# Deformable convolution: the four corners of an item weighed by two engines and summed in one VectorE instruction

## The chip, the cores and the metric

One core of one Trainium2 chip. The metric is the device time of one execution in microseconds, the median of three runs. The core has five engines that matter here: TensorE (PE), VectorE (DVE), ScalarE (ACT), GpSimd (POOL) and SyncE (SP). Each works through its own list of instructions in order; they meet at semaphores. SBUF is the working memory, PSUM the memory that TensorE writes.

## The reference

The input is x with 4 images, 128 channels and 48 by 48 positions, float32. Two layers with residuals are computed; the change touches the first alone, a deformable 3 by 3 convolution over the group-normalised x:

```python
om = conv(gn(x), w_offset, padding=1) + b_offset      # 27 numbers per position
dy, dx, mask = om[:, 0:18:2], om[:, 1:18:2], sigmoid(om[:, 18:])
py, px = dy + grid_y, dx + grid_x                      # per position and tap
def corner(yi, xi, wgt):                               # 0 outside the image
    return img[:, yi, xi] * wgt
col = (corner(y0, x0, (1-ly)*(1-lx)) + corner(y0, x0+1, (1-ly)*lx)
       + corner(y0+1, x0, ly*(1-lx)) + corner(y0+1, x0+1, ly*lx)) * mask
out = einsum(col, w_conv) + b_conv                     # then batch norm, relu, + x
```

So each of 9216 positions needs, for each of 9 taps, four rows of 128 channels from places that the data decide, weighted and added.

## The kernel before

**Tiles and loops.** The positions are cut into 24 chunks of 384 (`ALL`), each of three tiles of 128 positions (`TILES`). A chunk has 27 units (tap, tile), and they are worked off in items: in the inner chunks one tap with its three tiles, so nine items of three units; the first and last chunk (`BY_TILE`) go tile by tile, three taps to an item. A unit lies with its 128 positions on the partitions and 4 corners of 128 channels along them, in the buffer `g`, which has one place for each of the 27 units.

**An item's path.** GpSimd issues one indirect DMA for each unit (L348): 128 indices from `idx` fetch 128 rows of a table whose rows hold all four corners. ScalarE multiplies corner 0 of each unit by its weight into a PSUM buffer `PA` (`scale_item`, L604; two buffers, so it waits until VectorE is done with the item two before). VectorE (`lerp_item`, L817) makes nine instructions of 128 elements: for q = 1, 2 and 3 and each unit, corner times weight plus what `PA` holds, into `PA` for q = 1 and 2 and into `acc` (SBUF, five buffers) for q = 3. Between the three steps it waits for its own semaphore `lerped`. TensorE turns the three tiles (`turn_item`, L452, semaphore `turned`), ScalarE copies them to `cols` (`copy_cols`, L585, `copied`), and TensorE multiplies them by the tap's weights into the chunk's output bank (`conv_item`, L441, `conved`), one or two items later.

**The ring.** GpSimd issues an item's gathers when the item four before it has been turned (`LEAD`, L346) and when the place in `g` was used up in the chunk before (L343).

**Per chunk besides.** In chunk c VectorE computes positions, indices and weights for chunk c+1 (`indices`, L748 to L792) behind item 2: some 16 instructions of 27 to 54 elements per partition, the last of them four weights `wt` (L785, L787) and `vsum` (L792). It also takes one statistics instruction over the output of the chunk before (L802). TensorE makes the next offsets (L401) and turns small tiles; ScalarE copies and takes the sigmoid. Once per image (three times) VectorE runs the next image's statistics (L744) and a short chain for its scale.

**Behind the loop** come the batch norm, the relu, the second group norm and the second convolution, from about 990 us on; the change doesn't touch them. PSUM has eight banks: OMT, VU, TP0, TP1, CO0, CO1, PA0, PA1; the second layer uses all eight.

## Time and profile before

| | us |
|---|---|
| median of three runs | 1117.89 (1115.09 to 1125.02) |
| the profiled execution | 1114.17 |
| its span, first to last instruction | 1112.3 |

In the rows a time stands as start and duration, both in us from the span's start, or as busy time and mean in ns; in square brackets stands how long the engine was idle before and what ended that. "issue" means that the profile shows nothing that was waited for; "remote" a releaser that it doesn't know.

### The profile page before, as it was taken

Reading aid. Unit: us, or ns where it says so; the run is one execution under the profiler, and the core shown is the slowest. Engines: PE = TensorE matmul, PEld = TensorE weight load, DVE = VectorE, ACT = ScalarE, POOL = GpSimd, SP = SyncE. Lnnn points to the kernel's source line nnn. Section 1 sums busy time; section 2 is a strip of 40 time slices with the busy share of each in tenths; the row PEclk is TensorE's granted clock in tenths of the full one; section 3 lists DMA queues with packets and bytes.
Section 4 is the critical chain, followed back from the end, with each engine's and each line's share of the span. In section 5 each row is a group of like instructions: output and inputs, shape, how many; then the busy total and the mean of one; then the engine's idle time right before and its main releaser. Section 6 shows DMA issues by size and latency. Waiting matters only on the chain.

```text
span 1112.3 us, 10757 instructions
## 1 busy us (share of the span) xinstructions
PE 729.5 (66%) x2380; PEld 350.3 (31%) x2380; DVE 717.2 (64%) x2662; ACT 376.2 (34%) x1026; POOL 668.1 (60%) x731
## 2 busy tenths in 40 slices
PE   7567656656566666665666755756565664577998
PEld 5232222222222222322222322322222222266776
DVE  3567667567558567666667767666665765766664
ACT  3333334333333334333333335333333333333230
POOL 4655665666665666666656666566656665635462
PEclk9777676878577678778668777966966876658999
DMA  7655665565565566666656656566556565640111
GB/s 291 179 157 165 171 179 159 168 191 171 170 189 146 171 180 174 168 188 176 187 161 177 189 171 191 154 189 191 170 167 190 165 188 158 189 123 11 54 54 54
DMA packets 55972, 181.51 MB, mean 163 GB/s; under 512 B 10980, under 2 KB 11492, under 8 KB 55524
## 3 DMA queue, kind: packets, MB, share of 16 engines
q0 software_dynamic: 51840, 169.91, 53.1%
q1 hardware_dynamic: 3780, 10.32, 2.5%
q10 hardware_dynamic: 288, 0.59, 0.1%
q8 instruction: 20, 0.33, 0.1%
q14 instruction: 44, 0.36, 0.1%
HBM read 176.06 MB, written 4.72 MB: 163 GB/s over the span
## 4 chain that ended last, share of the span: by engine, by line
DVE 33%; issue 18%; PE 16%; another core or an unknown queue 11%; POOL 11%; DMA 9%; ACT 3%; DVEq 0%; POOLq 0%; SPq 0%; ACTq 0%
DVE PA L817 18%; POOL g L348 11%; DMA g<-corner_table,idx 8%; DVE acc L817 8%; PE TP L452 3%; PE TP L524 2%; PE PA L524 2%; PE CO L524 2%; PE OMT L401 2%; ACT PA L604 2%; PE CO L441 2%; PE OMT L524 1%; PE VU L524 1%; DVE low L760 0%
## 5 line engine op out<-in xcount | busy, mean ns | idle before, releaser
L348 POOL DMA_INDIRECT g<-corner_table,idx x648 | 612.7, 946 | 374.4 <-issue 167.1
L817 DVE SCALAR_TENSOR_TENSOR PA<-g,wt,PA 128x128 f32<-128x128 f32 x1296 | 376.4, 351 | 273.1 <-ACT PA L604 100.0
L452 PE MATMUL TP<-ident,acc 128*128 128x128 f32 x648 | 148.5, 351 | 354.2 <-issue 150.4
L604 ACT ACTIVATE PA<-g,wt 128x128 f32<-128x128 f32 x648 | 204.5, 356 | 400.6 <-DMA g<-corner_table,idx 205.6
L452 PEld LDWEIGHTS TP<-ident,acc 128*128 128x128 f32 x648 | 85.3, 172 | 508.7 <-issue 320.4
L441 PE MATMUL CO<-cols,wcs 128*128 128x384 f32 (+1 forms) x504 | 239.9, 582 | 1.8 <-ACT cols L585 1.8
L401 PE MATMUL OMT<-xn,woff 128*27 128x384 f32 (+2 forms) x450 | 206.1, 571 | 10.9 <-DVE wt L785 7.1
L817 DVE SCALAR_TENSOR_TENSOR acc<-g,wt,PA 128x128 f32<-128x128 f32 x648 | 186.9, 344 | 34.2 <-DVE PA L817 14.8
L585 ACT ACTIVATE cols<-TP 128x384 f32<-128x384 f32 (+1 forms) x217 | 101.3, 467 | 34.0 <-PE TP L452 21.5
L441 PEld LDWEIGHTS CO<-cols,wcs 128*128 128x128 f32 x504 | 99.8, 255 | 27.4 <-issue 23.2
L401 PEld LDWEIGHTS OMT<-xn,woff 128*27 128x27 f32 x450 | 38.7, 115 | 135.6 <-issue 119.4
L291 POOL TENSOR_TENSOR g<-xn 128x288 f32<-128x288 f32 (+1 forms) x60 | 41.4, 724 | 35.4 <-ACT xn L679 34.2
L577 ACT ACTIVATE vt<-VU 9x384 f32<-9x384 f32 x24 | 11.5, 478 | 86.6 <-remote 37.4
L427 PE MATMUL CO<-vt,ut 9*128 9x384 f32 (+1 forms) x56 | 39.8, 809 | 0.0
L566 ACT ACTIVATE mask<-OMT 128x27 f32<-128x27 f32 (+2 forms) x25 | 4.8, 192 | 80.8 <-DVE pos L758 44.3
L560 ACT ACTIVATE om<-OMT,boff 27x384 f32<-27x384 f32 (+2 forms) x25 | 13.8, 553 | 31.9 <-PE OMT L401 13.6
L757 DVE SCALAR_TENSOR_TENSOR low<-OMT,grid 128x54 f32<-128x54 f32 (+2 forms) x25 | 5.3, 211 | 23.7 <-remote 10.2
L570 ACT ACTIVATE std<-OMT,eps 128x1 f32<-128x1 f32 x4 | 1.0, 261 | 53.6 <-PE OMT L384 53.6
L283 POOL TENSOR_TENSOR x<-x,o 128x576 f32<-128x576 f32 x8 | 11.5, 1458 | 12.7 <-ACT o L667 12.6
L416 PE MATMUL VU<-ident,vsum 128*9 128x128 f32 x72 | 15.6, 339 | 2.8 <-issue 2.8
L427 PEld LDWEIGHTS CO<-vt,ut 9*128 9x128 f32 x56 | 13.3, 295 | 8.9 <-issue 8.9
L524 PE MATMUL OMT<-g,w 128*128 128x288 f32 x48 | 14.6, 445 | 2.2 <-DVE g L291 2.2
(125 smaller groups left out, 515.8 us busy)
## 6 DMA issues: line engine op xcount, KB each, us to landing
g<-corner_table,idx POOLq DMA_INDIRECT x648, 3.4
out_dram<-x SPq DMA_DIRECT2D x16, 288.0 KB, 2.1
x<-x_dram SPq DMA_DIRECT2D x3, 1152.0 KB, 7.9
wconv<-wconv_dram SPq DMA_DIRECT2D x1, 576.0 KB, 5.3
w<-w_dram SPq DMA_DIRECT2D x1, 576.0 KB
x<-x_dram ACTq DMA_DIRECT2D x1, 384.0 KB, 5.0
x<-x_dram SPq DMA_DIRECT2D x1, 384.0 KB, 4.8
x<-x_dram ACTq DMA_DIRECT2D x1, 192.0 KB, 3.5
```

The source lines that it names most:

```text
L291: return eng.tensor_tensor(mixed[:, m, first:first + rows, :], p, q, op)
L348: pl.indirect_dma_start(out=g[:, k, t].rearrange("p q c -> p (q c)"), out_offset=None, in_=tab_d, in_offset=bass.IndirectOffsetOnAxis(ap=i ...
L401: last = nc.tensor.matmul(OM[:, first * W:(first + rows) * W], woff[:, k, :], xn[:, row + k // 3:row + k // 3 + rows, k % 3:k % 3 + W], st ...
L416: last = nc.tensor.transpose(VT[:, t * P:(t + 1) * P], vsum[:, t, :], ident[:])
L427: nc.tensor.matmul(co_bank(c, t)[:, lo:hi], ut[:, c // CHUNKS % 2, :], vt[:, lo:hi], start=True, stop=False)
L441: last = nc.tensor.matmul(co_bank(c, t)[:, t * P:t * P + size], wcs[:, c // CHUNKS % 2, k, :], cols[:, s % TURNS, n * P:n * P + size], sta ...
L452: last = nc.tensor.transpose(TP[s % 2][:, n * P:(n + 1) * P], acc[:, s % SUMS, n, :], ident[:])
L524: last = nc.tensor.matmul(MX[h % 2][m][:, 0:HB], w, mixed[:, m, r:r + BR, :], start=(ky == 0), stop=(ky == 2))
L560: nc.scalar.activation(om[:, lo:hi], OM[:, lo:hi], ACT.Identity, bias=boff[:]).then_inc(om_copied, 1)
L585: nc.scalar.activation(cols[:, s % TURNS, 0:size], TP[s % 2][:, 0:size], ACT.Copy).then_inc(copied, 1)
L604: last = nc.scalar.activation(PA[s % 2][:, n * P:(n + 1) * P], g[:, k, t, 0, :], ACT.Copy, scale=wt[:, c % 2, 0, t, k:k + 1])
L817: last = nc.vector.scalar_tensor_tensor(acc[:, s % SUMS, n, :] if q == 3 else a, g[:, k, t, q, :], wt[:, c % 2, q, t, k:k + 1], a, ALU.mul ...
```

## The change

ScalarE multiplies corner 0 where it lies in `g`, by weights of its own (`wt0`, SBUF). VectorE multiplies corners 1 to 3 of all three units in place in one instruction (1152 elements per partition; the weights, each repeated over 128 channels, come from PSUM: `wt` now lies in the bank of `PA[1]`), without waiting for ScalarE. Then it waits for ScalarE and for its own product and adds the four corners of all units in one instruction that reads 1536 elements, across the corners, and writes 384 to `acc`. `indices` makes one more small instruction (`wt0`). Left out are ScalarE's waits for `PA` and, in `copy_cols`, for `conved`, VectorE's wait for `turned` and most of GpSimd's waits for `lerped`; TensorE signals `conved` only where somebody waits for it. The two semaphore counts per item are `sum_step`'s.

```diff
-        wt = sb("wt", [P, 2, 4, TILES, 9])
+        wt0 = sb("wt0", [P, 2, TILES, 9])
...
+        wt = PA[1][:, 0:2 * 4 * TILES * 9].rearrange("p (n q t k) -> p n q t k", n=2, q=4, k=9)
...
-                        pl.wait_ge(lerped, (first_item(c - 1) + used + 1) * LERP)
+                        if first_item(c - 1) + used > first_item(c) + i - LEAD:
+                            pl.wait_ge(sum_step, (first_item(c - 1) + used + 1) * 2)
...
-                last.then_inc(conved, 1)
+                if i in conv_signals(c):
+                    last.then_inc(conved, 1)
...
-                pe.wait_ge(lerped, (s + 1) * LERP)
+                pe.wait_ge(sum_step, (s + 1) * 2)
...
                 act.wait_ge(turned, s + 1)
-                if s >= TURNS:
-                    act.wait_ge(conved, s - TURNS + 1)
...
             def scale_item(c, i):
-                s = first_item(c) + i
                 act.wait_ge(gathered[i], landed(c, i))
-                if s > 1:
-
-                    act.wait_ge(lerped, (s - 1) * LERP)
-                for n, (k, t) in enumerate(items(c)[i]):
-                    last = nc.scalar.activation(PA[s % 2][:, n * P:(n + 1) * P], g[:, k, t, 0, :], ACT.Copy, scale=wt[:, c % 2, 0, t, k:k + 1])
+                for k, t in items(c)[i]:
+                    last = nc.scalar.activation(g[:, k, t, 0, :], g[:, k, t, 0, :], ACT.Copy, scale=wt0[:, c % 2, t, k:k + 1])
                 last.then_inc(scaled, 1)
...
                 for q in range(4):
-                    if q % 2:
+                    if q == 0:
+                        nc.vector.tensor_tensor(wt0[:, c % 2, n], my[:, 0, n], rest[:, n, 9:18], ALU.mult)
+                    elif q % 2:
...
-            def lerp_item(c, i):
+            def sum_item(c, i):
                 units = items(c)[i]
                 s = first_item(c) + i
+                (k, t), size = units[0], len(units)
+
+                if size > 1 and units[1][0] == k:
+                    corners, weights = g[:, k, t:t + size], wt[:, c % 2, :, t:t + size, k].rearrange("p q u -> p u q")
+                else:
+                    corners, weights = g[:, k:k + size, t], wt[:, c % 2, :, t, k:k + size].rearrange("p q u -> p u q")
+                if i == 0:
+                    dve.wait_ge(wt_ready, part_count(c))
                 dve.wait_ge(gathered[i], landed(c, i))
 
+                nc.vector.tensor_tensor(corners[:, :, 1:4, :], corners[:, :, 1:4, :],
+                                        weights[:, :, 1:4].unsqueeze(3).to_broadcast([P, size, 3, P]), ALU.mult).then_inc(sum_step, 1)
                 dve.wait_ge(scaled, s + 1)
-                for q in range(1, 4):
-                    if q > 1:
-                        dve.wait_ge(lerped, s * LERP + q - 1)
-                    if q == 3 and s >= SUMS:
-                        dve.wait_ge(turned, s - SUMS + 1)
-                    for n, (k, t) in enumerate(units):
-                        a = PA[s % 2][:, n * P:(n + 1) * P]
-                        last = nc.vector.scalar_tensor_tensor(acc[:, s % SUMS, n, :] if q == 3 else a, g[:, k, t, q, :],
-                                                              wt[:, c % 2, q, t, k:k + 1], a, ALU.mult, ALU.add)
-                    last.then_inc(lerped, 1)
+                dve.wait_ge(sum_step, 2 * s + 1)
+                nc.vector.tensor_reduce(acc[:, s % SUMS, 0:size, :], corners.rearrange("p u q c -> p u c q"), AX.X, ALU.add).then_inc(sum_step, 1)
```

Two new helpers count for `conved`: `conv_signals(c)` lists the items of a chunk at which TensorE signals (its first or, in the chunks that go by tile, seventh one, its last one, and in the last chunk the end of each tile), and `convs_to(c, i)` gives the count at such an item; the waits of `scale_weights`, `copy_v`, `copy_out` and `copy_out_tile` name the same items as before through them.

## Rows read from the trace of the kernel before

**Rows 1.** Page, engine totals: busy us (share of the span) and instructions.
```profile
PE 729.5 (66%) x2380; PEld 350.3 (31%) x2380; DVE 717.2 (64%) x2662; ACT 376.2 (34%) x1026; POOL 668.1 (60%) x731
```
**Rows 2.** Stretches: us; busy of PE, PEld, DVE, ACT, POOL; clock; DMA share, GB/s.
```profile
100.00:200.00 100.00, 64.20 (x179) 25.35 (x179) 64.36 (x250) 35.66 (x99) 60.36 (x64) 0.71 0.58 168
...
500.00:600.00 100.00, 64.20 (x179) 24.16 (x177) 65.72 (x246) 33.87 (x99) 62.52 (x67) 0.74 0.62 177
```
**Rows 3.** Timeline of GpSimd, 290 to 320 us: start, us, what [idle before].
```profile
297.83 0.94 POOL L348 DMA_INDIRECT g<-corner_table,idx  x1 [5.46 <-DVE PA L817]
299.08 0.95 POOL L348 DMA_INDIRECT g<-corner_table,idx  x1 [0.30 <-issue]
300.33 0.95 POOL L348 DMA_INDIRECT g<-corner_table,idx  x1 [0.30 <-issue]
301.58 0.95 POOL L348 DMA_INDIRECT g<-corner_table,idx  x1 [0.30 <-DVE acc L817]
...
315.62 0.94 POOL L348 DMA_INDIRECT g<-corner_table,idx  x1 [3.10 <-DVE PA L817]
```
**Rows 4.** All gathers (line 348): ns min/median/max, first and last start; time to landing.
```profile
L348 POOL DMA_INDIRECT g<-corner_table,idx x648: 940/946/1098, 16.4 to 989.5; - x162
...
DMA to landing us min/median/max: 3.4/3.4/3.4
```
**Rows 5.** Timeline of VectorE, 283 to 305 us, the same chunk.
```profile
284.24 0.21 DVE L757 SCALAR_TENSOR_TENSOR low<-OMT,grid 128x54 f32<-128x54 f32 x1 [0.41 <-issue]
...
286.86 0.17 DVE L792 SCALAR_TENSOR_TENSOR vsum<-inside,vm 128x27 f32<-128x27 f32 x1
286.96 0.86 DVE L817 SCALAR_TENSOR_TENSOR PA<-g,wt,PA 128x128 f32<-128x128 f32 x3
294.32 0.87 DVE L817 SCALAR_TENSOR_TENSOR PA<-g,wt,PA 128x128 f32<-128x128 f32 x3 [6.50 <-issue]
...
296.02 1.77 DVE L817 SCALAR_TENSOR_TENSOR PA<-g,wt,PA 128x128 f32<-128x128 f32 x6
297.83 0.86 DVE L817 SCALAR_TENSOR_TENSOR acc<-g,wt,PA 128x128 f32<-128x128 f32 x3
298.61 1.77 DVE L817 SCALAR_TENSOR_TENSOR PA<-g,wt,PA 128x128 f32<-128x128 f32 x6
```
**Rows 6.** Timeline of VectorE, 246 to 256 us, the chunk before that.
```profile
249.83 0.87 DVE L817 SCALAR_TENSOR_TENSOR PA<-g,wt,PA 128x128 f32<-128x128 f32 x3 [0.99 <-DVE PA L817]
252.66 0.86 DVE L817 SCALAR_TENSOR_TENSOR acc<-g,wt,PA 128x128 f32<-128x128 f32 x3 [1.96 <-remote]
...
255.49 0.61 DVE L817 SCALAR_TENSOR_TENSOR PA<-g,wt,PA 128x128 f32<-128x128 f32 x2 [1.18 <-DVE PA L817]
```
**Rows 7.** Page, the chain that ended last, by line.
```profile
DVE PA L817 18%; POOL g L348 11%; DMA g<-corner_table,idx 8%; DVE acc L817 8%; PE TP L452 3%; PE TP L524 2%; PE PA L524 2%; PE CO L524 2%; PE OMT L401 2%; ACT PA L604 2%; PE CO L441 2%; PE OMT L524 1%; PE VU L524 1%; DVE low L760 0%
```
**Rows 8.** Groups by line and shape: out<-in, count | busy us, mean ns | idle before.
```profile
L817 DVE SCALAR_TENSOR_TENSOR PA<-g,wt,PA 128x128 f32<-128x128 f32 x1296 | 376.4, 351 | 273.1 <-ACT PA L604 100.0 <-remote 80.3 <-issue 73.8
...
L604 ACT ACTIVATE PA<-g,wt 128x128 f32<-128x128 f32 x648 | 204.5, 356 | 400.6 <-DMA g<-corner_table,idx 205.6 <-DVE acc L817 121.7 <-issue 35.0
...
L817 DVE SCALAR_TENSOR_TENSOR acc<-g,wt,PA 128x128 f32<-128x128 f32 x648 | 186.9, 344 | 34.2 <-DVE PA L817 14.8 <-remote 12.5
...
L889 DVE BATCH_NORM_STATS2 bst<-x 128x6 f32<-128x288 f32 x32 | 12.3, 448 | 0.3
L744 DVE BATCH_NORM_STATS2 bst<-x 128x6 f32<-128x384 f32 x24 | 11.5, 547 | 5.0 <-DMA x<-x_dram 5.0
L283 DVE TENSOR_TENSOR x<-x,o 128x576 f32<-128x576 f32 x8 | 8.5, 1068 | 0.9 <-ACT o L667 0.9
L551 ACT ACTIVATE wcs<-wconv,gscale 128x1152 f32<-128x1152 f32 x4 | 5.0, 1250 | 0.0
L911 DVE TENSOR_TENSOR x<-x,CO 128x288 f32<-128x288 f32 x8 | 3.6, 446 | 0.0
L291 DVE TENSOR_TENSOR g<-xn 128x336 f32<-128x336 f32 x4 | 2.7, 749 | 1.0 <-ACT xn L679 1.0
```

More of the change, by code:

```diff
@@ L8 @@
 ACT = mybir.ActivationFunctionType
+AX = mybir.AxisListType
 P = 128
@@ L27 @@
 RSTEPS = 4 + 2 * NEWTON
-LERPS = 3 * TILES
 STEPS = 6
@@ L37 @@
 TILE_ROWS = 3
-LERP = 3
 LEAD = 4
@@ L117, in landed, with conv_signals, convs_to @@
     return 16 * sum(len(items(e)[i]) for e in range(c + 1) if i < len(items(e)))
+def conv_signals(c):
+    shift = (TILES - 1) * len(TAP_SETS) if c in BY_TILE else 0
+    tiles = [(t + 1) * len(TAP_SETS) - 1 for t in range(TILES - 1)] if c == ALL - 1 else []
+    return sorted({shift, len(items(c)) - 1, *tiles})
+def convs_to(c, i=None):
+    i = len(items(c)) - 1 if i is None else i
+    assert i in conv_signals(c)
+    return sum(len(conv_signals(e)) for e in range(c)) + conv_signals(c).index(i) + 1
 BANDS = 4
@@ L234, in build @@
         scaled = sem("scaled")
-        lerped = sem("lerped")
+        sum_step = sem("sum_step")
         turned = sem("turned")
@@ L549, in scale_weights @@
                 if b > 1:
-                    act.wait_ge(conved, first_item((b - 1) * CHUNKS))
+                    act.wait_ge(conved, convs_to((b - 1) * CHUNKS - 1))
                 nc.scalar.activation(wcs[:, b % 2].rearrange("p k c -> p (k c)"), wconv[:].rearrange("p k c -> p (k c)"),
@@ L574, in copy_v @@
                 if c:
-                    act.wait_ge(conved, first_item(c - 1) + (1 if c - 1 not in BY_TILE else (TILES - 1) * len(TAP_SETS) + 1))
+                    act.wait_ge(conved, convs_to(c - 1, (TILES - 1) * len(TAP_SETS) if c - 1 in BY_TILE else 0))
                 nc.scalar.activation(vt[:], VT, ACT.Copy).then_inc(v_copied, 1)
@@ L588, in copy_out_tile @@
                 lo, hi = t * P, (t + 1) * P
-                act.wait_ge(conved, first_item(ALL) if t == TILES - 1 else first_item(ALL - 1) + (t + 1) * len(TAP_SETS))
+                act.wait_ge(conved, convs_to(ALL - 1, None if t == TILES - 1 else (t + 1) * len(TAP_SETS) - 1))
                 nc.scalar.activation(o[:, (ALL - 1) * CP + lo:(ALL - 1) * CP + hi], co_bank(ALL - 1, t)[:, lo:hi],
@@ L593, in copy_out @@
             def copy_out(c):
-                act.wait_ge(conved, first_item(c + 1))
+                act.wait_ge(conved, convs_to(c))
                 nc.scalar.activation(o[:, c * CP:(c + 1) * CP], CO[c % 2][:, 0:CP], ACT.Identity, bias=params[:, 0:1]).then_inc(out_copied, 1)
             def scale_item(c, i):
-                s = first_item(c) + i
                 act.wait_ge(gathered[i], landed(c, i))
-                if s > 1:
-                    act.wait_ge(lerped, (s - 1) * LERP)
-                for n, (k, t) in enumerate(items(c)[i]):
-                    last = nc.scalar.activation(PA[s % 2][:, n * P:(n + 1) * P], g[:, k, t, 0, :], ACT.Copy, scale=wt[:, c % 2, 0, t, k:k + 1])
+                for k, t in items(c)[i]:
+                    last = nc.scalar.activation(g[:, k, t, 0, :], g[:, k, t, 0, :], ACT.Copy, scale=wt0[:, c % 2, t, k:k + 1])
                 last.then_inc(scaled, 1)
@@ L842, in _ @@
                 for k in range(len(items(c))):
-                    lerp_item(c, k)
+                    sum_item(c, k)
                     if c and k == (2 if c in BY_TILE else 7):
```

## The prediction

> **What bounds the kernel now.** I read the page's engine totals first [rows 1]: no engine is busy for more than two thirds of the span, so the bound is a wait or a chain, and it has to be looked for by stage. The table of stretches [rows 2] shows the long loop over 24 chunks as even: VectorE 64 to 66 us and GpSimd 60 to 63 us in each 100 us, and 64 to 67 gathers. The work behind it (from 985 us on) holds nothing that the diff touches.
>
> In GpSimd's timeline [rows 3] the reader is to see the pitch: undisturbed, a gather starts every 1.25 us (0.95 busy, 0.30 of issue), whether a wait stands in front of it (301.58) or not (300.33). The first gather starts at 16.4 us and the last at 989.5 us [rows 4]. At the pitch 647 steps take 808.8 us; they took 973.1. So 164 us are lost, 6.85 us for each of the 24 chunks, and a chunk takes 33.75 + 6.85 = 40.6 us. The same timeline shows how: in this chunk one wait of 5.46 us and, 18 us later, an echo of 3.10 us (5.16 and 2.80 over the normal 0.30). A gather may start only when the item four before it has been turned, so a hole goes round once more.
>
> VectorE's timeline of the same chunk [rows 5] has the cause. From 284.24 to 286.96 us VectorE runs the index burst for the next chunk (16 small instructions); then come the first three steps of an item (0.86 us), and then 6.50 us of idleness before the second three, which wait for nothing but VectorE's own first three. The profile calls it issue. With 0.41 us before the burst VectorE was away from the corners for 0.41 + 2.72 + 6.50 = 9.6 us; GpSimd lost 5.16 of it, so the ring absorbs about 4.4 us. In another chunk the same place shows several small holes (0.99, 1.96 and 1.18 us), all at waits for VectorE itself [rows 6]. Undisturbed, an item takes VectorE 2.59 us (296.02 to 298.61), far below the 3.75 us of its three gathers. So GpSimd's pitch is the floor, and holes behind VectorE's index burst are what lies on top. The chain that ended last agrees: VectorE's corner lines are its largest named part [rows 7].
>
> **The change, part by part.** *VectorE's item.* Nine instructions go (351 and 344 ns each [rows 8], at 0.26 us from start to start); a product over 3x3x128 = 1152 elements and a sum that reads 1536 come. Neither is in the trace. Two rows of one kind of instruction give the price: 384 elements take 547 ns, 288 take 448, that is 1.03 ns per element and 151 ns fixed [rows 8]. A product-like instruction with one operand in PSUM and 288 elements takes 446 ns, so that line holds for a PSUM operand too, and the product is 1.34 us. The sum is 1.73 us by the same line, if reading across the four corners (a step of 512 bytes) costs nothing extra. Bounds: if it went by elements written (384), 0.55 us; from above by the slowest row per element, 749 ns for 336, or 1.78 ns each: 2.88 us. I take 1.73, since the 446 ns row, whose SBUF input and output step by two elements, lies on the line, and the two slow rows (749 ns for 336, 1068 for 576) read two inputs from SBUF, which the sum doesn't. With 0.04 us for the wait of the sum on the product (as at 297.83 [rows 5]) and 0.09 of overlap with the next product (0.35 long, 0.26 apart), an item is 1.34 + 0.04 + 1.73 - 0.09 = 3.02 us: 0.43 longer than now, hidden under 3.75.
>
> The Trainium skill (Vector Engine (DVE) Microarchitecture Reference, Measured stream behaviour on trn2) speaks against my value: a port keeps its full rate only in runs of at least two adjacent words, and one source that hops at every element cost 1.73 ns per column. By that the sum would take 2.81 us. It also reports a one-source operation that alternates between two regions and writes one word for two reads at the full rate, which is nearer to this sum. No row here shows either.
>
> *VectorE's chunk.* 9 x 3.02 = 27.2, the burst 2.72, the added small weight instruction 0.10, one statistics instruction 0.55, the wait ahead of the burst 0.41: 31.0 us against GpSimd's 33.75. The cover is 2.75 us; a hole beyond that makes VectorE the bound.
>
> *The hole behind the burst.* The item behind the burst has two waits on VectorE itself now and will have one, and VectorE issues two instructions per item in place of nine. The trace doesn't say what makes the hole, so its bounds are 0 and 6.50 us. I take half, 3.25, for half the waits. Then VectorE is away for 0.41 + 2.72 + 0.10 + 3.25 = 6.5 us. The ring absorbs more: from landing to the finished item it was ScalarE's 0.95 (three of 356 ns, overlapped) and then 2.59; it will be 1.34 + 0.04 + 1.73 = 3.1, some 0.45 less, so 4.4 becomes about 4.9. Lost: 1.6 us, and an echo in the proportion 2.80 to 5.16, 0.9: 2.5 us per chunk, 60 in all. VectorE's chunk with that hole, 34.2, still fits in 36.25.
>
> *ScalarE.* In place it writes SBUF. The nearest row, SBUF to SBUF, takes 1250 ns for 1152 elements, and from it to the 356 ns of 128 it is 0.87 ns per element, so the two forms cost about the same; were the new one half as long again, three would be 1.6 us of an item's 3.75, on an engine that is 34% busy [rows 1]. Its wait for the PSUM buffer goes; what is late next is the landing, 3.4 us from issue [rows 4]. The sum now waits for ScalarE in place of the first step; behind it stands only the next item's product. ScalarE's 1.0 us starts with the same landing as the product's 1.34, so it costs nothing unless ScalarE is held by a copy, then some 0.1 us.
>
> *The waits left out* on GpSimd, ScalarE and TensorE, and TensorE's fewer increments: each is implied by a wait that stays. GpSimd's pitch is the same with and without one, so nothing. The weights in PSUM and the extra small array: 0.10 us per chunk, counted.
>
> *The sum.* Three images' statistics (six instructions of 547 ns and a chain of small ones) now meet less cover; I add 3 us each, 10. Lost after: 60 + 10 = 70 in place of 164: 94 saved. The profiled execution took 1114.2 us (span 1112.3), so 1020; the median of the three timed runs lies 3.7 above it: 1024. With no hole at all some 15 us are left at the loop's two ends: 150 saved, 964 (968 on the median's scale).
>
> **The rivals.** *A, the hole stays whole.* For it: the burst is the same and its end is still followed by a wait of VectorE on itself. Against: instructions fall to a fourth. Away 9.7 us, lost 4.8 + 2.6 = 7.4 in a chunk like the one shown (7.96 now): 24 x 0.5 = 12 saved, the statistics take 10 back: 1112, or 1116 on the median's scale. No change.
>
> *B, the sum streams slower than one element per 1.03 ns, and VectorE becomes the bound.* Place: the second instruction of each item. At 1.78 ns an item is 4.17, a chunk 37.5 + 3.8 = 41.3 without a hole and 44.6 with 3.25, against 40.6 now: 17 to 96 us longer, 1135 to 1214. It decides from where 9 items + 3.8 + 3.25 pass 40.6: 3.73 us per item, 2.44 for the sum, 1.49 ns per element. For it: no row has a step of 512 bytes, and the rows with 1.6 to 1.8 ns show that VectorE can be slowed. Against: the rows with a step of two are not. Middle 1175.
>
> By the Trainium skill's 1.73 ns (the section named above) an item is 4.10 us, a chunk 44.0 with a hole of 3.25, and the time 1198: inside B, and its chance is part of B's.
>
> *C, the change doesn't unload GpSimd's ring,* because ScalarE or TensorE is late in its place. TensorE is busy 64 us of 100 [rows 2], 26 of a chunk's 40.6; it fits in 36. Time near now.
>
> **How the numbers follow.** Forecast 0.55, A 0.12, B 0.29, C 0.04. The predicted time is the forecast's, 1024, and its own range is 965 to 1090 (no hole; a hole of 5.5). Below 965 I leave 0.04; B's lower half belongs in the range, so it reaches to 1180 and leaves 0.12 above. A measurement of this kernel can tell 1% from no change. Faster by over that: 0.55 from the forecast, 0.04 from A and C: 0.59. Within: 0.07 from A, 0.02 from C, 0.02 from B: 0.11. Slower: 0.27 from B, 0.03 from A and C: 0.30.
>
> **What would show it.** Right: gathers at 1.25 us with waits of about 1.6 us once per chunk, the product near 1.34 us, the sum near 1.73, the gap behind the burst at most half. Wrong: a sum above 2.4 us with VectorE busy throughout the loop (B); 6 us of idleness between product and sum behind the burst (A); GpSimd waiting for TensorE's turn while VectorE waits for ScalarE (C).

## The result, and the profile after

The changed kernel takes 1136.59 us (median of 10 runs, 1133.14 to 1141.38), the kernel before on the same chip 1116.49 (10 runs, 1110.0 to 1125.02): the ratio is 1.018 with a 95% interval of 1.015 to 1.022. It is slower by 1.8%. All ratios here and below leave out executions over 1.5% above the fastest of their kernel. The forecast was 1024 us, and faster; what came is its rival B, at the end that rival gave for no hole at all, 1135 us. That lies inside the stated range, which had been stretched to 1180 for this rival.

The page's engine totals of the kernel after, to be held against [rows 1]:

```profile
PE 745.9 (66%) x2380; PEld 355.0 (31%) x2380; DVE 1033.1 (91%) x1152; ACT 373.1 (33%) x1026; POOL 668.0 (59%) x731
```

VectorE issues fewer than half the instructions (1152 for 2662) and is busy 316 us longer. The same two stretches as in [rows 2], with the same columns:

```profile
100.00:200.00 100.00, 63.62 (x178) 24.85 (x176) 96.87 (x102) 33.71 (x96) 60.05 (x64) 0.73 0.58 167
500.00:600.00 100.00, 63.79 (x172) 23.52 (x172) 97.07 (x107) 34.44 (x102) 65.19 (x69) 0.74 0.63 181
```

The third figure pair is VectorE: 97 us of 100, where it was 64 to 66. Before, no engine was the bound; now one is. The groups of the page that answer to [rows 4] and [rows 8] (busy us, mean ns of one, then the idle time before them):

```profile
L365 POOL DMA_INDIRECT g<-corner_table,idx x648 | 612.7, 945 | 393.5 <-issue 183.9
...
L836 DVE TENSOR_REDUCE acc<-g 128x384 f32<-128x1536 f32 (+1 forms) x217 | 599.6, 2763 | 24.7 <-issue 2.6
...
L832 DVE TENSOR_TENSOR g<-g,PA 128x1152 f32<-128x1152 f32 (+1 forms) x217 | 289.9, 1336 | 3.9 <-DMA g<-corner_table,idx 3.9
L617 ACT ACTIVATE g<-g,wt 128x128 f32<-128x128 f32 x648 | 211.5, 389 | 237.4 <-DMA g<-corner_table,idx 234.9
```

The product is what was forecast, 1.34 us. The sum is not: 2.76 us in place of 1.73. Both together have 29 us of idle time ahead of them in the whole run, where VectorE's corner lines had 307 [rows 8]. The timeline of VectorE at the same index burst as [rows 5] shows the item and the missing hole:

```profile
293.52 0.21 DVE L770 SCALAR_TENSOR_TENSOR low<-OMT,grid 128x54 f32<-128x54 f32 x1 [1.75 <-remote]
...
296.00 0.18 DVE L807 SCALAR_TENSOR_TENSOR vsum<-inside,vm 128x27 f32<-128x27 f32 x1
296.09 1.34 DVE L832 TENSOR_TENSOR g<-g,PA 128x1152 f32<-128x1152 f32 x1
297.54 2.79 DVE L836 TENSOR_REDUCE acc<-g 128x384 f32<-128x1536 f32 x1
300.25 1.34 DVE L832 TENSOR_TENSOR g<-g,PA 128x1152 f32<-128x1152 f32 x1
301.69 2.79 DVE L836 TENSOR_REDUCE acc<-g 128x384 f32<-128x1536 f32 x1
```

From product to product it is 4.16 us (296.09 to 300.25), over the 3.75 us in which GpSimd issues an item's gathers. Behind the burst nothing is lost: the sum follows its product after 0.11 us, where 6.50 us stood before. The chain that ended last is now VectorE's two lines, 65% of the span (it was 26% [rows 7]):

```profile
DVE acc L836 43%; DVE g L832 22%; PE TP L542 2%; PE PA L542 2%; PE CO L542 2%; DMA g<-corner_table,idx 1%; PE OMT L542 1%; PE VU L542 1%; POOL g L365 1%; DVE bst L757 1%; ACT g L617 1%; PE CO L458 1%; DVE ost L817 1%; DVE low L773 0%
```

GpSimd's waits have become smaller and more: 136 pauses of over 0.45 us, 1.4 us on average beyond the normal 0.30, where before had 58 of 2.8. VectorE now falls behind by 0.4 us at every item, and the ring passes that on. The two largest groups (us in all, times, longest; the first is mostly the normal 0.30):

```profile
POOL g L365 <- issue: 183.9, 534, 1.4
POOL g L365 <- PE TP L470: 165.4, 104, 4.8
```

### The profile page after: what moved, and what is told of

It is laid out like the page before. It is cut to its first block, busy times and chain, and to the rows that moved or that the text cites. A ratio compares the mean times of both kernels' runs of the same rounds, so it can differ in the third digit from the quotient of the medians.

```text
span 1135.9 us, 8469 instructions
## 1 busy us (share of the span) xinstructions
PE 745.9 (66%) x2380; PEld 355.0 (31%) x2380; DVE 1033.1 (91%) x1152; ACT 373.1 (33%) x1026; POOL 668.0 (59%) x731
## 4 chain that ended last, share of the span: by engine, by line
DVE 73%; PE 11%; issue 10%; ACT 2%; DMA 2%; POOL 1%; another core or an unknown queue 1%; DVEq 0%; SPq 0%; ACTq 0%; POOLq 0%
DVE acc L836 43%; DVE g L832 22%; PE TP L542 2%; PE PA L542 2%; PE CO L542 2%; DMA g<-corner_table,idx 1%; PE OMT L542 1%; PE VU L542 1%; POOL g L365 1%; DVE bst L757 1%; ACT g L617 1%; PE CO L458 1%; DVE ost L817 1%; DVE low L773 0%
## 5 line engine op out<-in xcount | busy, mean ns | idle before, releaser
L836 DVE TENSOR_REDUCE acc<-g 128x384 f32<-128x1536 f32 (+1 forms) x217 | 599.6, 2763 | 24.7 <-issue 2.6
L470 PE MATMUL TP<-ident,acc 128*128 128x128 f32 x648 | 152.7, 358 | 371.0 <-DVE acc L836 229.4
L832 DVE TENSOR_TENSOR g<-g,PA 128x1152 f32<-128x1152 f32 (+1 forms) x217 | 289.9, 1336 | 3.9 <-DMA g<-corner_table,idx 3.9
L617 ACT ACTIVATE g<-g,wt 128x128 f32<-128x128 f32 x648 | 211.5, 389 | 237.4 <-DMA g<-corner_table,idx 234.9
L458 PE MATMUL CO<-cols,wcs 128*128 128x384 f32 (+1 forms) x504 | 247.3, 598 | 0.0
L458 PEld LDWEIGHTS CO<-cols,wcs 128*128 128x128 f32 x504 | 102.2, 261 | 25.5 <-issue 20.6
L418 PEld LDWEIGHTS OMT<-xn,woff 128*27 128x27 f32 x450 | 38.8, 115 | 126.5 <-issue 120.9
L307 POOL TENSOR_TENSOR g<-xn 128x288 f32<-128x288 f32 (+1 forms) x60 | 41.4, 727 | 35.3 <-ACT xn L692 34.2
L444 PE MATMUL CO<-vt,ut 9*128 9x384 f32 (+1 forms) x56 | 40.5, 824 | 0.0
L427 PEld LDWEIGHTS OMT<-ident,om 27*128 27x128 f32 x72 | 9.3, 202 | 25.0 <-issue 24.0
L925 DVE SCALAR_TENSOR_TENSOR x<-VU,params,x 128x288 f32<-128x288 f32 x8 | 4.1, 515 | 13.5 <-PE VU L542 13.5
```

The source lines that it names most:

```text
L307: return eng.tensor_tensor(mixed[:, m, first:first + rows, :], p, q, op)
L418: last = nc.tensor.matmul(OM[:, first * W:(first + rows) * W], woff[:, k, :], xn[:, row + k // 3:row + k // 3 + rows, k % 3:k % 3 + W], st ...
L444: nc.tensor.matmul(co_bank(c, t)[:, lo:hi], ut[:, c // CHUNKS % 2, :], vt[:, lo:hi], start=True, stop=False)
L458: last = nc.tensor.matmul(co_bank(c, t)[:, t * P:t * P + size], wcs[:, c // CHUNKS % 2, k, :], cols[:, s % TURNS, n * P:n * P + size], sta ...
L470: last = nc.tensor.transpose(TP[s % 2][:, n * P:(n + 1) * P], acc[:, s % SUMS, n, :], ident[:])
L617: last = nc.scalar.activation(g[:, k, t, 0, :], g[:, k, t, 0, :], ACT.Copy, scale=wt0[:, c % 2, t, k:k + 1])
```

## The experiments

The theory after the result, S: the sum's step between corners makes it 1.7 ns per element, an item 4.15 us, and VectorE the bound. Against it stood that a reduction simply costs that much, and that the waits or ScalarE's weighing matter. Diffs are against the kernel after unless said otherwise. They are shortened. Runs of one round shared a chip; the kernel before lay between 1112 and 1141 us in these rounds, and at both 1141 and 1116 in two rounds on the chip numbered 3. So the ratio to it is the measure, and differences of one or two points between rounds are not read. "Chunk" is the time from the first gather's start to the last's, over 24, from the view of the gathers [rows 4]; it was 40.5 before and 41.4 after. With six items ahead the last gathers are issued earlier, so there it comes out too short.

| run | us | ratio, 95% | chunk, us | mean gather, ns |
|---|---|---|---|---|
| e1_near_sum | 1076.8 | 0.972 (0.965 to 0.979) | 39.0 | 946 |
| e2_two_adds | 1070.0 | 0.965 (0.960 to 0.970) | 38.7 | 1064 |
| h1_waits_only | 1109.6 | 0.996 (0.992 to 1.000) | 40.5 | 946 |
| h2_nine_products | 1128.0 | 1.016 (1.007 to 1.024) | 41.1 | 1047 |
| e3_adds_through_psum | 1083.4 | 0.954 (0.949 to 0.959) | 39.3 | 946 |
| e4_own_corner_psum | 1080.5 | 0.953 (0.950 to 0.957) | 39.0 | 946 |
| h3_weights_in_sbuf | 1094.6 | 0.966 (0.962 to 0.971) | 39.8 | 1169 |
| e5_own_corner_six_ahead | 1100.3 | 0.994 (0.989 to 0.998) | 39.4 | 948 |
| e6_two_adds_six_ahead | 1079.2 | 0.979 (0.968 to 0.991) | 39.0 | 1059 |
| h4_before_six_ahead | 1118.9 | 1.011 (1.001 to 1.021) | 40.6 | 948 |
| h5_after_six_ahead | 1151.7 | 1.044 (1.033 to 1.055) | 41.4 | 948 |
| e7_half_convolution | 1088.3 | 0.957 (0.948 to 0.966) | 39.6 | 945 |
| e8_burst_one_item_later | 1088.1 | 0.956 (0.948 to 0.964) | 39.5 | 948 |
| e9_vector_alone | 1081.5 | 0.973 (0.966 to 0.981) | 38.9 | 946 |
| e10_ten_more_signals | 1134.3 | 1.019 (1.012 to 1.027) | 40.8 | 946 |
| h6_ten_more_writes | 1132.9 | 1.016 (1.008 to 1.024) | 41.4 | 947 |
| e11_burst_in_two | 1075.4 | 0.964 (0.954 to 0.973) | 39.0 | 947 |
| e12_two_adds_burst_in_two | 1069.5 | 0.958 (0.951 to 0.965) | 38.9 | 1061 |

**The sum's step.** e1_near_sum:

```diff
-  tensor_reduce(acc[...], corners.rearrange("p u q c -> p u c q"), AX.X, ALU.add)
+  near = corners.rearrange("p u q c -> p u (q c)").rearrange("p u (c q) -> p u c q", q=4)
+  tensor_reduce(acc[...], near, AX.X, ALU.add)
```

> The sum reads the same 1536 elements as rows of four neighbouring words in place of words 512 bytes apart, so what is summed are four neighbouring channels of one corner and not four corners; all else as in the changed kernel. Theory S (the step between the corners is what slows the sum): the sum falls from 2.78 us to about 1.73, VectorE's item to 3.02, below the 3.75 of three gathers; the loop goes back to GpSimd's pitch and the time to 965 to 1025 us, near 975 if no hole comes back behind the burst. Rival R (this operation costs 1.7 ns per element whatever it reads): the sum stays at 2.78 and the time at 1137.

The groups of this run:

```profile
L837 DVE TENSOR_REDUCE acc<-g 128x384 f32<-128x1536 f32 (+1 forms) x217 | 378.8, 1746 | 50.5 <-ACT g L617 23.8
L832 DVE TENSOR_TENSOR g<-g,PA 128x1152 f32<-128x1152 f32 (+1 forms) x217 | 291.2, 1342 | 65.4 <-DMA g<-corner_table,idx 57.4
```

Same operation, same count, same size of output, four neighbouring words in place of four words 512 bytes apart: 1.75 us for 2.76. The step is the cause, shown; the change falls from 1.018 to 0.972. But it does not fall to the forecast's 0.92, although the sum now has the forecast's price within 0.02 us. That is a second error, taken up below. One place in the timeline of e1 shows what it looks like (TensorE, ScalarE and VectorE):

```profile
294.62 0.49 PE L433 MATMUL VU<-ident,vsum 128*9 128x128 f32 x3
295.04 1.47 PE L418 MATMUL OMT<-xn,woff 128*27 128x384 f32 x4
300.21 0.48 ACT L595 ACTIVATE vt<-VU 9x384 f32<-9x384 f32 x1 [6.74 <-remote]
300.60 0.97 ACT L617 ACTIVATE g<-g,wt 128x128 f32<-128x128 f32 x3
301.60 1.75 DVE L837 TENSOR_REDUCE acc<-g 128x384 f32<-128x1536 f32 x1 [4.27 <-ACT g L617]
302.08 0.87 PE L470 MATMUL TP<-ident,acc 128*128 128x128 f32 x3 [5.57 <-ACT cols L602]
```

VectorE's sum waits 4.27 us for ScalarE's weighing. ScalarE stands in front of its copy `vt`, which waits for TensorE's three turns of `vsum`. These end at 295.11, and nothing more runs on TensorE from 296.5 to 302.08, yet the copy starts at 300.21: TensorE's signal reaches ScalarE 5.1 us late. The granted clock was 1.0 of full speed (2.4 GHz) until 300.3, so a slow TensorE isn't it. The same happens at 527 us, with 5.1 us again, and VectorE's waits for the turned offsets ahead of the burst are in part of this kind (42.4 us in nine "remote" waits).

**The same sum without the step.** e2_two_adds:

```diff
-  tensor_reduce(acc[...], corners.rearrange("p u q c -> p u c q"), AX.X, ALU.add)
+  tensor_tensor(corners[:, :, 0:2, :], corners[:, :, 0:2, :], corners[:, :, 2:4, :], ALU.add)
+  dve.wait_ge(sum_step, 3 * s + 2)
+  tensor_tensor(acc[...], corners[:, :, 0, :], corners[:, :, 1, :], ALU.add)
```

> The one sum becomes two additions over unbroken rows: corners 0 and 1 plus corners 2 and 3 in place (768 elements), then the two halves into acc (384), with one more wait of VectorE on itself; the result is the same. If 1.03 ns per element and 151 ns hold for two SBUF inputs beside GpSimd's gathers: 0.94 and 0.55 us, an item of 1.34 + 0.04 + 0.94 + 0.04 + 0.55 - 0.09 = 2.82, time 965 to 985. Rival: two SBUF inputs stream at 1.6 ns while GpSimd issues, as the 1068 ns row for 576 elements did: 1.38 and 0.77, an item of 3.48, a chunk of 35 and a time of 980 to 1000. If the holes behind the burst come back with the third wait, up to 60 us more.

Faster than both kernels, 3.5% below before, but 70 us above the higher of its two forecasts, and 10 above that with the 60 us for holes. Its groups:

```profile
L365 POOL DMA_INDIRECT g<-corner_table,idx x648 | 689.3, 1064 | 253.2 <-issue 186.1
L832 DVE TENSOR_TENSOR g<-g,PA 128x1152 f32<-128x1152 f32 (+1 forms) x217 | 291.7, 1344 | 129.7 <-DMA g<-corner_table,idx 125.1
...
L836 DVE TENSOR_TENSOR g<-g 128x768 f32<-128x768 f32 (+1 forms) x217 | 207.5, 956 | 41.1 <-ACT g L617 13.2
...
L838 DVE TENSOR_TENSOR acc<-g 128x384 f32<-128x384 f32 (+1 forms) x217 | 121.1, 558 | 8.0 <-issue 0.4
```

The additions take 0.96 and 0.56 us, where the line from [rows 8] gives 0.94 and 0.55. VectorE now waits for landings (129.7 us ahead of the product). What is new is the first line: the gathers take 1064 ns on average, not 945. GpSimd's timeline beside the additions:

```profile
282.23 0.95 POOL L365 DMA_INDIRECT g<-corner_table,idx  x1 [0.30 <-issue]
283.48 1.60 POOL L365 DMA_INDIRECT g<-corner_table,idx  x1 [0.30 <-issue]
285.38 0.95 POOL L365 DMA_INDIRECT g<-corner_table,idx  x1 [0.30 <-issue]
```

VectorE's two additions run from 283.31 to 284.86, just then, and the gather of 283.48 takes 0.65 us more. Three runs ask whether the two SBUF inputs do it. e3_adds_through_psum and e4_own_corner_psum keep one operand of every addition in PSUM; h3_weights_in_sbuf goes the other way:

```diff
 e3: -  activation(g[:, k, t, 0, :], g[:, k, t, 0, :], ACT.Copy, scale=...)
     +  activation(PA[0][:, n * P:(n + 1) * P], g[:, k, t, 0, :], ACT.Copy, scale=...)
     +  part += corner 1;  part += corner 2;  acc = part + corner 3        (part is PA[0])
 e4: +  tensor_tensor(part, corners[:, :, 1, :], weights of corner 1, ALU.mult)
     +  part += corner 0;  part += corner 2;  acc = part + corner 3
 h3: -  wt = PA[1][...]
     +  wt = sb("wt", [P, 2, 4, TILES, 9])
```

> As e2_two_adds, but ScalarE writes its weighted corner into one PSUM bank instead of in place, and VectorE adds the three other corners to it one after another, three additions of 384 elements each with one operand in PSUM and one in SBUF; one bank only, so ScalarE waits for an item's last addition before it weighs the next. In e2_two_adds the gathers took 1064 ns on average instead of the 945 of before and after. Theory C (an addition with both operands in SBUF is what lengthens the gathers running beside it): they go back to about 950 ns; 648 x 0.115 = 74 us come off GpSimd, which sets the end there, and VectorE's item of 1.34 + 3 x 0.56 = 3.0 us still fits under a pitch of 3.75 us: about 995 us (980 to 1025). Theory D (any denser work of VectorE on the gathered rows lengthens them): mean stays at 1050 or above and the time at 1065 to 1085. Theory E (what costs is that VectorE's item hangs on ScalarE through a single bank, as before): gathers at 950 ns but holes of several us at each chunk's start are back, 1075 to 1115.

> As e3_adds_through_psum, but ScalarE weighs in place as in the change, and VectorE itself puts the second corner's product (384 elements) into the PSUM bank, the other two (768) in place; three additions as there. ScalarE no longer waits for VectorE. VectorE's item: 0.56 + 0.96 + 3 x 0.56 = 3.2 us, with burst and statistics some 32.5 us per chunk of the 33.75 that GpSimd needs. Theory C: gathers at about 950 ns and 995 to 1030 us, at or a little above e3_adds_through_psum. Theory D: gathers at 1050 ns or above, 1070 to 1090. Theory E: this one clearly below e3_adds_through_psum, since only that one has the wait back.

> As e2_two_adds, but the nine rows' weights stand in SBUF as before the change, so the one-instruction product reads both operands from SBUF. Theory C: the 1.52 us of additions per item lengthen its three gathers by 0.36 us together; 1.34 us more of such work lengthen them by about 0.3 more, a mean of 1150 to 1180 ns, a pitch of 4.4 us per item and 1110 to 1140 us. If the weights, which are broadcast words and not a stream of rows, don't count: 1064 ns and 1070 us as in e2_two_adds.

The gathers' groups of e4 and of h3 (e3's has 946 ns too):

```profile
L365 POOL DMA_INDIRECT g<-corner_table,idx x648 | 612.8, 946 | 337.8 <-issue 186.8
```

```profile
L365 POOL DMA_INDIRECT g<-corner_table,idx x648 | 757.7, 1169 | 213.1 <-issue 182.8
```

So theory C holds for the gathers: 946 ns where no instruction of an item reads two operands from SBUF, 1064 with 1.5 us of them per item, 1169 with 2.9 us. VectorE's own additions are hardly lengthened (565 ns with PSUM, 558 without; 611 in h3 for the second). But the 75 us that GpSimd gets back in e3 and e4 come back as waits, 344 and 338 us of idleness for e2's 253, and a chunk takes 39 us in all three. The expected 995 us was missed by both. h3 met its forecast of the gathers (1150 to 1180 ns) and not of the time (1110 to 1140 us): its GpSimd pauses for only 3 us in all beyond the normal 0.30, so 27 gathers of 1.17 + 0.30 us, 39.7 us, are its chunk, and GpSimd is its bound. Theory E falls too, since e4, without the wait of ScalarE, is like e3. By ratio these two are the best versions, 4.6% and 4.7% below before; e2 ran on another chip, so whether they beat it isn't settled.

**The waits and the number of instructions.** h1_waits_only is the kernel before with only the implied waits and signals left out; h2_nine_products is e2 with the product as nine instructions again, in place.

```diff
 h1 (against before), among others:
     -  if s >= TURNS:
     -      act.wait_ge(conved, s - TURNS + 1)
     -  if q == 3 and s >= SUMS:
     -      dve.wait_ge(turned, s - SUMS + 1)
 h2: -  tensor_tensor(corners[:, :, 1:4, :], corners[:, :, 1:4, :], weights, ALU.mult)
     +  for q in range(1, 4):
     +      for k, t in units:
     +          scalar_tensor_tensor(g[:, k, t, q, :], g[:, k, t, q, :], wt[...], PA[0][:, 0:P], ALU.mult, ALU.add)
```

> The kernel before with the implied waits and signals alone left out (GpSimd, ScalarE, TensorE and VectorE's wait for turned); its nine instructions, its buffers and its own waits stay. Theory (they cost nothing): 1116 within 0.5%, the holes of 4 to 6.5 us behind the index burst as they were. Rival (the holes come from the waits and signals that VectorE and its neighbours handle): holes at most half, 1030 to 1080.

> As the kernel with two additions, but the product again as nine instructions of 128 elements, of the kernel before's form (corner times weight plus a PSUM row, here of zeros), in place, and the weights again in SBUF; no chain through PA, and three waits of VectorE on itself become two. An item costs 9 x 0.26 + 0.09 + 0.04 + 0.94 + 0.04 + 0.55 - 0.09 = 3.9 us, a chunk 39. Theory H1 (the holes come with many VectorE instructions per item): idle of 4 to 6.5 us behind each burst between the ninth product and the first addition, 43 to 45 us per chunk, 1170 to 1230. Rival H2 (the holes came with the chain through PA and ScalarE's writes to it): no hole, VectorE busy throughout, about 1075 to 1090.

The waits left out are worth 0.4% (0.0 to 0.8%). The holes stay: VectorE's products of h1 have 264 us of idleness ahead of them where before had 273 [rows 8].

```profile
L829 DVE SCALAR_TENSOR_TENSOR PA<-g,wt,PA 128x128 f32<-128x128 f32 x1296 | 376.3, 351 | 263.6 <-remote 92.3
```

h2 brings the nine instructions back and makes VectorE the bound again (95 and 94 us of 100 in the stretches of [rows 2]), with little idleness ahead of its products, 5.9 us in all (and 47.0 ahead of the first addition, 21.1 of it in five holes):

```profile
L836 DVE SCALAR_TENSOR_TENSOR g<-g,wt,PA 128x128 f32<-128x128 f32 x1944 | 520.1, 340 | 5.9 <-DMA g<-corner_table,idx 4.2
```

Its 1128 us lies between the ranges of H1 and H2; H2's sign nearly came true, and its time did not, for an item takes 3.98 us and some 2 us of idleness per chunk are left. So in both kernels in which VectorE is the bound the holes are all but gone, and neither the implied waits nor the nine instructions alone bring them.

**What holds the faster versions at 39 us.** Six rivals were tried. The ring first, in e4, e2, before and after:

```diff
-LEAD = 4
+LEAD = 6
```

> As e4_own_corner_psum, with LEAD = 6 in place of 4: GpSimd may be six items ahead of the turned items instead of four. There the gathers take 946 ns and VectorE's item 3.2 us, yet GpSimd waits 80.2 us on what another step releases and 57.5 us on the turn of an item, in pieces of up to 3.2 us about twice per chunk. Theory L (the ring of four items is too short for VectorE's burst and what follows it): two more items are 7.5 us of slack, nearly all of these 138 us go, ratio to before 0.85 to 0.90, on that chip 960 to 1015 us. Theory M (VectorE or the offsets' chain is what is late, and the ring only shows it): GpSimd's waits stay above 100 us and the ratio stays at 0.94 to 0.96.

> As e2_two_adds with LEAD = 6. There GpSimd's gathers take 1064 ns beside the additions and its waits are down to 36.6 and 17.5 us. Theory L: some 45 of these 54 us go, ratio 0.92 to 0.93 (it was 0.965), and e5_own_corner_six_ahead is faster than this one by the 75 us of the longer gathers. Theory M: 0.955 to 0.97.

> The kernel before with LEAD = 6 and nothing else. Its trace has 194 us of GpSimd's waits behind VectorE's holes (101.3, 40.3, 28.8 and 23.8 us). Theory L: the hole itself stays, but a ring longer by 7.5 us takes up most of the 6.85 us lost per chunk: ratio 0.86 to 0.90, and the hole would never have needed the change. Theory M: the hole is on the path in another way (the next chunk's indices come late too): ratio 0.97 to 1.0.

> The kernel after with LEAD = 6 and nothing else. VectorE is busy 97% of the loop there with items of 4.15 us, so a longer ring gives it nothing: ratio to before 1.01 to 1.02 as the change itself, VectorE still at 97%, under every theory; below 1.0 would mean that the sum's 2.78 us was not what set the end.

All four come out slower than with four ahead, by 1.1 to 4.1 points of the ratio; only h4 shared a round with its counterpart (0.1 to 2.1%), and for e6 the intervals meet. h5 missed its forecast of 1.01 to 1.02. Theory L falls. VectorE's groups of e5 from 100 to 900 us say why a longer ring is no help:

```profile
L833 DVE TENSOR_TENSOR g<-g,PA 128x768 f32<-128x768 f32 x187 | 176.3, 943 | 0.0
L841 DVE TENSOR_TENSOR PA<-PA,g 128x384 f32<-128x384 f32 x187 | 106.0, 567 | 82.1 <-ACT g L617 39.5 <-remote 12.4 <-DVE PA L837 8.3
```

The rows have always landed (no idleness ahead of the product; 40.0 us in e4), and VectorE idles 82 us one instruction later (50.2 in e4). What the longer ring costs lies at the loop's two ends. With chunks counted from 0 and by VectorE's writes to `acc`, a chunk takes as long as with four ahead from the first item of chunk 3 to that of chunk 22: 38.8 us in e5 and e4, 41.1 and 41.2 in h5 and after, 40.0 and 40.3 in h4 and before. But chunk 3 starts 12.5, 7.1 and 7.5 us later, and the last chunk takes 8.1, 7.4 and 7.5 us longer. (e6: 38.6 us for e2's 38.8, chunk 3 9.4 us later, the last chunk 2.7 us shorter.) At the start GpSimd pauses 11.6 us in e5, until 64.5 us (12.8 in h5, 10.5 in h4). It waits there for a place in `g`, not for the second chunk's indices, which are ready at 55.8: the first chunk goes by tile and uses that place with its seventh item, which ends at 63.8. The same wait stands with four ahead (6.1 us in e4, 8.0 in after, 4.9 before). Why the last chunk takes longer isn't explained.

Then TensorE, with its convolution halved, and the place of the burst (`index_place` one item later):

```diff
 e7: -  matmul(co_bank[..., t * P:t * P + size], wcs[...], cols[..., n * P:n * P + size], ...)
     +  matmul(co_bank[..., t * P:t * P + size // 2], wcs[...], cols[..., n * P:n * P + size // 2], ...)
 e8: -  return (0, 4) if n == 1 else (n - 1, 2)
     +  return (0, 4) if n == 1 else (n - 1, 3)
```

> As e4_own_corner_psum, but the matmuls of the items' convolution take only the first half of their columns; the other half of every output lacks the taps' share. In e4 they cost TensorE 195 us of 800 (9.5 us per chunk) and TensorE is busy 64 us of 100. Theory T (TensorE, in the order it runs its work, sets the 39.0 us per chunk): some 4.7 us per chunk go, 24 x 4.7 = 113 us at most: ratio to before 0.85 to 0.90. Theory N (it isn't TensorE but waits between VectorE, ScalarE and GpSimd): ratio 0.94 to 0.955 as e4.

> As e4_own_corner_psum, with the index burst of the next chunk behind an item's fourth item in place of its third, on VectorE and with ScalarE's masks. In e4 VectorE waits for the turned offsets 19.8 + 6.0 + 5.8 us in all ahead of the burst. Theory O (the offsets come late for the burst, and what waits there runs through ScalarE's masks to the next items): the waits ahead of the burst go, and those behind it shrink: ratio 0.92 to 0.945. Theory N (the place doesn't matter, the coupling of VectorE and ScalarE at the burst does): 0.945 to 0.965.

Neither moves the ratio (0.957 and 0.956). In e7 these matmuls took 417 ns in place of e4's 572, so 27% of their time went and not half; the granted clock was lower, 0.67 to 0.71 in four stretches against 0.70 to 0.76. TensorE was busy 55 to 60 us of 100 there against 60 to 63, and the chunk was 39.6 us: TensorE's busy time is not what sets it.

Then ScalarE: e9_vector_alone.

```diff
-  scale_item(c, k)                                                  (ScalarE)
+  tensor_tensor(corners 1 to 3, corners 1 to 3, their weights, ALU.mult)
+  tensor_tensor(part, corners[:, :, 0, :], weights of corner 0, ALU.mult)
+  part += corner 1;  part += corner 2;  acc = part + corner 3
```

> As e4_own_corner_psum, but ScalarE weighs nothing: VectorE itself puts the first corner's product (384 elements) into the PSUM bank and the other three (1152) in place, then the three additions. Its item: 0.55 + 1.34 + 3 x 0.56 = 3.5 us, a chunk 31.5 + 2.6 + 1 = 35.1 us, still over GpSimd's 33.75. Theory K (VectorE and ScalarE waiting for each other around the burst costs the 39 us): the time falls to VectorE's own work, 24 x 3.5 = 84 us off at most, ratio to before 0.88 to 0.92, and VectorE is busy over 90% of the loop. Theory N2 (what holds the versions at 39 us is elsewhere, GpSimd's waits for turned items or late landings): ratio 0.945 to 0.97, VectorE waiting for gathers.

Theory K falls by the time, 38.9 us per chunk. But this run shows a hole without any other engine in it. Its timeline of VectorE:

```profile
274.41 0.18 DVE L797 SCALAR_TENSOR_TENSOR vsum<-inside,vm 128x27 f32<-128x27 f32 x1
274.51 1.35 DVE L823 TENSOR_TENSOR g<-g,PA 128x1152 f32<-128x1152 f32 x1
275.77 0.56 DVE L827 TENSOR_TENSOR PA<-g,PA 128x384 f32<-128x384 f32 x1
281.47 0.57 DVE L830 TENSOR_TENSOR PA<-PA,g 128x384 f32<-128x384 f32 x1 [5.14 <-remote]
282.18 0.57 DVE L832 TENSOR_TENSOR PA<-PA,g 128x384 f32<-128x384 f32 x1
```

Line 830 waits for line 827 alone, which ended at 276.33. Its own signal comes 5.1 us late, as in [rows 5]. To see whether the burst's nine signals pile up ahead of it, ten one-word writes were put behind the burst, with signals (e10) and without (h6):

```diff
+  for n in range(10):
+      memset(spare[:, 10 * part + n:10 * part + n + 1], 0.0)      (e10: .then_inc(spare_step, 1))
```

> As e9_vector_alone, with ten one-word writes of VectorE behind each index burst, each with a signal to a semaphore that nobody waits for. Theory Q (VectorE's signals pile up behind a burst and are handed out one by one, 0.7 to 1.4 us apart): ten more make every hole behind a burst 7 us or more, about 24 x 5 = 120 us or more on the time, ratio to before above 1.05. Theory R (number of signals doesn't matter): only the writes' own 1 us per chunk, 24 us at most, ratio 0.97 to 1.0, as in h6_ten_more_writes.

> The same ten writes without their signals: the control. Under both theories the writes' own 1 us per chunk at most, VectorE busy 84 to 90% of the loop: ratio 0.97 to 1.0. Only the difference between the two runs speaks for theory Q.

The two are alike, so theory Q falls: the number of signals doesn't matter. But both cost more than the 1 us per chunk allowed: 0.0425 of the ratio over e9 for h6, some 47 us, 2 us per chunk. The rows of h6 show how. First the waits of VectorE, then its timeline behind a burst:

```profile
DVE spare L801 <- issue: 66.7, 82, 1.4
...
DVE g L827 <- issue: 16.5, 20, 1.4
```

```profile
253.60 0.17 DVE L799 SCALAR_TENSOR_TENSOR vsum<-inside,vm 128x27 f32<-128x27 f32 x1
253.72 0.31 DVE L801 MEMSET spare<- 128x1 f32 x9
254.67 0.06 DVE L801 MEMSET spare<- 128x1 f32 x1 [0.64 <-issue]
255.34 1.35 DVE L827 TENSOR_TENSOR g<-g,PA 128x1152 f32<-128x1152 f32 x1 [0.61 <-issue]
```

A write that waits for nothing stands still for 0.64 us behind 18 small instructions and nine others like it. Two lengths recur over the run, about 0.65 and 1.34 us. So these stops aren't waits for a semaphore of the program; that the late signals of 5 us have the same cause isn't shown. In most of the stops no DMA packet that brings instructions runs: in 86 of the 101 of over 0.5 us ahead of h6's writes and corner lines, and in 28 of before's 36 of over 2.5 us ahead of its corner lines. Whether it is the supply of instructions in another way, or the recording that every run here carries, no run tells. The last pair cut the burst in half (the seven instructions up to the indices behind the third item, the other eleven behind the fourth), in e4 and in e2; theory S there is not the theory S of e1:

```diff
-  indices(c + 1, part)                         behind item 2
+  indices(c + 1, part, halves=(0,))            behind item 2
+  indices(c + 1, part, halves=(1,))            behind item 3
```

> As e4_own_corner_psum, with the index burst in two: the seven instructions up to the indices behind the third item as before, the other eleven behind the fourth. Theory S (a run of small instructions drains something that refills slowly, so that shorter runs leave no gap): VectorE's gaps behind the burst go, and GpSimd's waits with them: 35 to 37 us per chunk, ratio to before 0.87 to 0.92. Theory U (the gaps have another cause, or are not what holds the versions at 39 us): 0.945 to 0.965.

> The same cut in e2_two_adds, whose gathers are lengthened to 1064 ns (36.9 us per chunk without any wait). Theory S: 37 to 37.5 us per chunk, ratio 0.93 to 0.945, slower than e11_burst_in_two. Theory U: 0.955 to 0.97.

No gain (0.964 and 0.958, intervals that meet those of e4 and e2). So the versions near 39 us don't share one bound. In h3 it is GpSimd's gathers, with hardly a pause. In e1 and e4, whose gathers alone would take 33.7 us per chunk, it is GpSimd's pauses of 5.3 us per chunk on top. In e1 the profile puts 69.3 us of GpSimd's waits down to "remote", signals ahead of which it finds no instruction that gave them, as at 300.21 above; in e4 it is 80.2 us, in e2 17.5, in h3 1.8. Why TensorE's and VectorE's signals come late, and why they hardly do where the gathers are long, stays open.

## Why the prediction was wrong, step by step

- *What bounds the kernel now.* GpSimd's pitch of 1.25 us is right, and stands in every kernel without two-input SBUF work. That a hole behind the burst passes to GpSimd less the ring's 4.4 us is not: with two items more in the ring (h4_before_six_ahead) a chunk of the middle of the loop takes 40.0 us for 40.3. Nor are holes behind the burst all that lies on top: [rows 8] put 100.0 of the 273.1 us ahead of VectorE's products down to ScalarE's weighing.
- *The product*, 1.34 us: measured 1.336.
- *The sum*, the step that failed: "The sum is 1.73 us by the same line, if reading across the four corners (a step of 512 bytes) costs nothing extra." It costs 1.01 us extra (2.76 for 1.75 in e1), by the full-size form's 2776 ns (2776 - 151)/1536 = 1.71 ns per element. The bound of 2.88 us from the slowest row held; the value was taken near the wrong row. A step of two elements that costs nothing said little about a step of 128. And the slow rows (749 and 1068 ns) were no evidence either way: two SBUF inputs, for which they were set aside, cost e2's additions next to nothing (956 ns for 768 elements, where the line gives 942), and the fastest instructions of those two rows, 505 and 759 ns, lie near the line's 497 and 744. GpSimd runs the same two lines at that time.
- The Trainium skill (Vector Engine (DVE) Microarchitecture Reference, Measured stream behaviour on trn2) gave 1.73 ns per column for one source that hops at every element; the trace agrees, 1.71. Its other sentence, that a one-source operation alternating between two regions keeps the full rate, which the prediction called nearer to this sum, does not carry over to four corners in this kernel.
- *VectorE's chunk.* 9 x 4.15 + 3.8 = 41.2 us without a hole; measured 41.4. This is rival B, with its item of 4.17 us, its point of decision (2.44 us for the sum) passed by 0.3, and its 1135 us against 1136.6. The 0.10 us for one more small instruction isn't there: the burst has 18 instructions before and after, since `wt0` takes the place of the first corner in `wt`.
- *The hole behind the burst*: forecast 3.25, measured none. That half the waits makes half the hole isn't borne out: h2 has two waits of VectorE on itself per item, as before, and only five long holes; e9 has four and the hole of 5.14 us. e1, with one such wait, has three stops of 4.3 to 6.9 us between product and sum, but these are waits for ScalarE, which itself waits for TensorE's late signal. Why the hole is gone where VectorE is the bound isn't known.
- *The loss per chunk*, the second mis-sized term: even with the sum at its price, e1 takes 39.0 us where 33.75 + 2.5 = 36.25 were forecast, a loss of 5.3. So a right sum would have given about 0.97, not 0.92. The forecast derived the loss from VectorE's hole alone; in e1 late signals of TensorE are part of what stands in its place, and how large a part isn't shown.
- *ScalarE*: 389 ns per weighing for 356; 0.1 us per item, on no path in after (VectorE had 97 us of 100).
- *The waits left out*: nothing was forecast; 0.4% (0.0 to 0.8%).

## What to carry to other kernels

Before many instructions are folded into one, look at the step of the innermost axis that the one has to read: here a sum over four words 512 bytes apart took 2.76 us, the same sum as two plain additions 1.51, and that turned a loss of 1.8% into a gain of 3.5%. Equal times don't show an equal bound: h3 and e4 both take 39 to 40 us per chunk, h3 because its gathers alone do, e4 because 5.3 us of pauses lie on 33.7. And look at when a signal arrives, not only at when the instruction that gives it ends. An addition with both operands in SBUF was paid for on GpSimd's side, in longer gathers; look at the length of those too.

## What the runs showed that was not expected

- A reduction of 1536 elements to 384 takes 1.75 us over neighbouring words and 2.76 us over words 512 bytes apart.
- Gathers issued by GpSimd go from 946 ns to 1064 and 1169 as VectorE reads both operands from SBUF for 0, 1.5 and 2.9 us of an item; the single one beside the additions took 1.60 us. The Trainium skill (SBUF — State Buffer, Who interferes with whom) says that a VectorE instruction with two SBUF inputs contends with a GpSimd instruction that reads SBUF; the trace agrees, since the gathers are back at 946 ns with one operand in PSUM, and here it is GpSimd that is lengthened, VectorE hardly (558 ns).
- Behind a run of some twenty small VectorE instructions, instructions that wait for nothing start with gaps of about 0.65 or 1.34 us (82 times at the writes of h6). Ten one-word writes of 0.06 us cost 2 us per chunk there.
- Signals come late on two engines: VectorE's own by 5.1 us in e9, TensorE's by 5.1 us in e1, at full granted clock and with TensorE idle.
- Letting gathers run six items ahead instead of four left the middle of the loop as it was and cost time at its two ends.
